# Local attention: normalizing the weighted sum in place of the probabilities

**Profiler page.** The page is one execution under the profiler, slowest core; times in us unless marked ns, Lnnn a source line. Parts: engine busy times, 40 slices in busy tenths (PEclk is TensorE's granted clock), DMA queues, the critical chain, the costliest instruction groups (busy, mean ns, idle before and its releaser), DMA issues. The chain is left out here.

```text
span 505.9 us, 7789 instructions; the slowest of 8 cores (496.7 to 505.9 us)
## 1 busy us (share of the span) xinstructions
PE 385.8 (76%) x2704; PEld 289.0 (57%) x2704; DVE 342.0 (68%) x837; ACT 252.9 (50%) x725; POOL 189.0 (37%) x164
## 2 busy tenths in 40 slices
PE   4888888878979688787965466867578879777785
PEld 4657777655655565545754345644256458454575
DVE  2466667665747566586754699899966964859643
ACT  1332433442346483494836556845333847358461
POOL 1024333300634506436010244465791730916301
PEclk9997999999977989999899698889879998999999
DMA  8930000000000000000000000000000000000000
GB/s 226 327 113 0 2 2 0 2 1 0 1 2 0 2 1 0 1 2 0 2 1 0 1 1 1 0 1 0 1 2 0 1 2 2 0 2 0 1 1 21
DMA packets 1046, 9.14 MB, mean 18 GB/s; under 512 B 112, under 2 KB 112, under 8 KB 752
## 3 DMA queue, kind: packets, MB, share of 16 engines
q1 hardware_dynamic: 1008, 8.65, 5.5%
HBM read 8.39 MB, written 0.26 MB: 17 GB/s over the span
## 5 line engine op out<-in xcount | busy, mean ns | idle before, releaser
L1879 POOL TENSOR_TENSOR loc_qk_sb<-loc_qk_sb,loc_by_sin_sb 128x512 f32<-128x512 f32 x32 | 44.7, 1397 | 74.4 <-DVE loc_by_sin_sb L1734 74.4
L1389 POOL TENSOR_TENSOR ssm_read_sb<-ssm_state_sb,ssm_c_row_sb 128x512 f32<-128x512 f32 x32 | 42.4, 1326 | 52.5 <-ACT ssm_c_row_sb L1368 24.1
L1885 POOL TENSOR_TENSOR loc_inv_norm_sb<-loc_ss_sb,neg_half_sb 128x8 f32<-128x8 f32 x32 | 56.1, 1758 | 13.2 <-DVE loc_ss_sb L1743 12.7
L186 PE MATMUL psum<-pack_first_sb 128*128 128x128 f32 x348 | 50.8, 305 | 6.6 <-DMA pack_first_sb<-pack_first 6.6
L1854 ACT ACTIVATE loc_prob_sb<-psum,loc_neg_top_sb 128x128 f32<-128x128 f32 x128 | 45.2, 382 | 19.2 <-DVE loc_neg_top_sb L1762 18.9
L186 PEld LDWEIGHTS psum<-pack_first_sb 128*128 128x128 f32 x348 | 49.3, 221 | 9.2 <-DMA pack_first_sb<-pack_first 6.6
L1178 PE MATMUL psum<-ssm_read_sb,pack_first_sb 128*128 128x256 f32 x128 | 38.6, 431 | 4.9 <-DVE ssm_gated_sb L1260 2.5
L1752 DVE SCALAR_TENSOR_TENSOR loc_qk_sb<-loc_inv_norm_sb,loc_qk_sb 128x512 f32<-128x512 f32 x32 | 31.7, 1002 | 12.6 <-POOL loc_inv_norm_sb L1885 11.4
L1592 PE MATMUL psum<-pack_loc_sb,loc_hT_sb 128*128 128x512 f32 x64 | 34.5, 651 | 3.5 <-ACT loc_hT_sb L1827 3.5
L1836 ACT ACTIVATE loc_square_sb<-psum 128x512 f32<-128x512 f32 x32 | 19.5, 610 | 24.8 <-DVE loc_by_sin_sb L1734 16.7
L1644 PEld LDWEIGHTS psum<-loc_kT_sb,loc_qT_sb 64*64 64x64 f32 (+1 forms) x512 | 25.4, 171 | 11.0 <-issue 7.5
(11 more groups left out here) (206 smaller groups left out, 930.5 us busy)
## 6 DMA issues: line engine op xcount, KB each, us to landing
pack_loc_sb<-pack_loc SPq DMA_DIRECT2D x1, 4232.0 KB, 27.9
pack_lin_sb<-pack_lin SPq DMA_DIRECT2D x1, 1926.0 KB, 13.6
pack_moe_sb<-pack_moe SPq DMA_DIRECT2D x1, 768.0 KB, 7.8
pack_ssm_sb<-pack_ssm SPq DMA_DIRECT2D x1, 679.0 KB, 29.1
pack_first_sb<-pack_first SPq DMA_DIRECT2D x1, 332.0 KB, 5.4
x_sb<-x SPq DMA_DIRECT2D x1, 256.0 KB, 3.4
out<-x_sb SPq DMA_DIRECT2D x1, 256.0 KB, 2.0
```

The lines of the kernel that those rows point to most:

```text
L186: k.nc.tensor.matmul(out[:, 0:P], k.ident[:], k.ident[:], start=True, stop=True)
L1389: nc.gpsimd.tensor_tensor(read[:, s], state[:, s], c_row[:, s:s + 1, :].broadcast_to([P, C, W]), ALU.mult).then_inc(read_ready, 1)
L1879: nc.gpsimd.tensor_tensor(qk[:, j, half], qk[:, j, half], by_sin[:, j, half], ALU.add)\
L1885: nc.gpsimd.tensor_tensor(inv_norm[:, s, j, of(b)], ss[:, s, j, of(b)], k.neg_half[:, 0:HEADS], ALU.pow)\
```

**Timings so far.**

- time, median of 3 runs: 507.0 us (506.58 to 507.36)
- the profiled execution's own time: 507.64 us
- its span on the slowest core (core 5): 505.9 us
- spans of the 8 cores: 496.7 to 505.9 us
- mean granted TensorE clock of the cores: 0.937 to 0.956 of full speed
- busy, TensorE matmuls: 385.8 us (76%)
- busy, TensorE weight loads (overlap the matmuls): 289.0 us (57%)
- busy, VectorE: 342.0 us (68%)
- busy, ScalarE: 252.9 us (50%)
- busy, GpSimd: 189.0 us (37%)

**Task.**

```python
def local_attention(q, k, v):            # 8 heads of 64, windows of 64 rows
    ...                                  # each window looks at itself and the one before
    sim = jnp.einsum('bhwid,bhwjd->bhwij', bq, bk)
    sim = jnp.where(mask, -jnp.finfo(sim.dtype).max, sim)
    attn = jax.nn.softmax(sim, axis=-1)
    return jnp.einsum('bhwij,bhwjd->bhwid', attn, bv)

def _layer(x, ...):
    h = shift_token(x)
    q, k, v = jnp.split(h @ wqkv, 3, axis=-1)
    q, k = rotary_xpos(l2norm(q) * qs, l2norm(k) * ksc)
    o = local_attention(q, k, v)
    x = x + o @ wo
    h = layernorm(shift_token(x)) @ w1 + b1
    a, g = jnp.split(h, 2, axis=-1)
    return x + a * jax.nn.gelu(g, approximate=False) @ w2 + b2
```

**Change tried.** The probabilities stay undivided; TensorE transposes the exponentials as they are. VectorE inverts the sums of two steps at once (`invert_totals`), GpSimd repeats each inverse sum over the 64 dimensions of its head (`widen_totals`), TensorE transposes that array (`spread_totals`), ScalarE copies the result to SBUF (`copy_totals`), and VectorE multiplies the weighted sum in PSUM by it (`divide`, now once per half). ScalarE's copy of the weighted sum is gone. The order of some steps changes with it, and two new SBUF buffers (`inv_wide`, `inv_T`) are added.

```diff
@@ -1561,6 +1562,7 @@
 
     def score_bank(a): return psum[:, 4 + a, :]
     def o_bank(half): return psum[:, 4 + 2 * half, :]
+    def total_bank(half): return psum[:, 5 + 2 * half, :]
     ATTN = psum[:, 5, 0:SEQ_LEN]
 
 
@@ -1648,7 +1650,7 @@
         last.then_inc(scores_in_psum, 1)
 
     def transpose_prob(pe, l, s, a):
-        pe.wait_ge(prob_ready, STEPS * unit(l, s) + a + 1)
+        pe.wait_ge(exp_ready, STEPS * unit(l, s) + a + 1)
         for g in range(4):
             last = nc.tensor.transpose(score_bank(a)[:, g * P:(g + 1) * P], prob[:, a, g * P:(g + 1) * P], k.ident[:])
         last.then_inc(prob_T_in_psum, 1)
@@ -1669,6 +1671,15 @@
                         prob_T[:, 2 * half + e, 2 * c * P + cols.start:2 * c * P + cols.stop], start=True, stop=True)
         last.then_inc(oT_in_psum, 1)
 
+    def spread_totals(pe, l, s, half):
+
+        n = unit(l, s)
+        pe.wait_ge(inv_wide_ready, 2 * n + half + 1)
+        pe.wait_ge(prob_T_ready, STEPS * n + 2 * half + 2)
+        for g in range(STEPS):
+            last = nc.tensor.transpose(total_bank(half)[:, g * P:(g + 1) * P], inv_wide[:, half, g * P:(g + 1) * P], k.ident[:])
+        last.then_inc(totals_in_psum, 1)
+
     def attention_out(pe, l, s):
         pe.wait_ge(oT_ready, 2 * unit(l, s) + 2)
         for j in range(T):
@@ -1762,15 +1773,20 @@
         nc.vector.tensor_reduce(neg_top[:, a, :], by_row(score_bank(a)), AX.X, ALU.max, negate=True)\
           .then_inc(top_ready, 1)
 
-    def divide(dve, l, s, a):
-
-        i = STEPS * unit(l, s) + a
-        dve.wait_ge(exp_ready, i + 1)
-        nc.vector.reciprocal(inv_total[:, a, :], total[:, a, :]).then_inc(inv_total_ready, 1)
-        dve.wait_ge(inv_total_ready, i + 1)
-        nc.vector.tensor_tensor(by_row(prob[:, a]), by_row(prob[:, a]),
-                                inv_total[:, a, :].unsqueeze(2).broadcast_to([P, STEPS, P]),
-                                ALU.mult).then_inc(prob_ready, 1)
+    def invert_totals(dve, l, s, half):
+
+        dve.wait_ge(exp_ready, STEPS * unit(l, s) + 2 * half + 2)
+        nc.vector.reciprocal(inv_total[:, 2 * half:2 * half + 2, :], total[:, 2 * half:2 * half + 2, :])\
+          .then_inc(inv_total_ready, 1)
+
+    def divide(dve, l, s, half):
+
+        dve.wait_ge(oT_in_psum, 2 * unit(l, s) + half + 1)
+        dve.wait_ge(totals_ready, 2 * unit(l, s) + half + 1)
+        after(dve, attn_in_psum, unit(l, s))
+        nc.vector.tensor_tensor(oT[:, HALF * half:HALF * (half + 1), :],
+                                o_bank(half).rearrange("p (c n) -> p c n", n=SEQ_LEN),
+                                inv_T[:, half].rearrange("p (c n) -> p c n", n=SEQ_LEN), ALU.mult).then_inc(oT_ready, 1)
 
     def add_attention(dve, l, s):
         dve.wait_ge(attn_in_psum, unit(l, s) + 1)
...
@@ -1859,12 +1875,9 @@
         act.wait_ge(prob_T_in_psum, STEPS * unit(l, s) + a + 1)
         nc.scalar.activation(prob_T[:, a, :], score_bank(a), ACT.Copy).then_inc(prob_T_ready, 1)
 
-    def copy_oT(act, l, s, half):
-        act.wait_ge(oT_in_psum, 2 * unit(l, s) + half + 1)
-
-        after(act, attn_in_psum, unit(l, s))
-        nc.scalar.activation(oT[:, HALF * half:HALF * (half + 1), :],
-                             o_bank(half).rearrange("p (c n) -> p c n", n=SEQ_LEN), ACT.Copy).then_inc(oT_ready, 1)
+    def copy_totals(act, l, s, half):
+        act.wait_ge(totals_in_psum, 2 * unit(l, s) + half + 1)
+        nc.scalar.activation(inv_T[:, half], total_bank(half), ACT.Copy).then_inc(totals_ready, 1)
 
     def gate(act, l, s, c):
         act.wait_ge(up_done, C * unit(l, s) + c + 1)
@@ -1884,6 +1897,13 @@
         pool.wait_ge(ss_ready[b], T * unit(l, s) + j + 1)
         nc.gpsimd.tensor_tensor(inv_norm[:, s, j, of(b)], ss[:, s, j, of(b)], k.neg_half[:, 0:HEADS], ALU.pow)\
           .then_inc(inv_norm_ready[b], 1)
+
+    def widen_totals(pool, l, s, half):
+
+        pool.wait_ge(inv_total_ready, 2 * unit(l, s) + half + 1)
+        nc.gpsimd.tensor_copy(inv_wide[:, half].rearrange("p (g e d) -> p e g d", e=2, d=HEAD_DIM),
+                              inv_total[:, 2 * half:2 * half + 2, :].unsqueeze(3).broadcast_to([P, 2, STEPS, HEAD_DIM]))\
+          .then_inc(inv_wide_ready, 1)
 
     def ffn_rstd(pool, l, s):
         pool.wait_ge(f_var_ready, unit(l, s) + 1)
...
                 return k.sbuf(f"{name}{1 if follow else 2}_{n}", shape, FP32, work)
             neg_top = sb("neg_top", [P, STEPS, STEPS])
             total = sb("total", [P, STEPS, STEPS])
             inv_total = sb("inv_total", [P, STEPS, STEPS])
+            inv_wide = sb("inv_wide", [P, 2, 512])
             prob = sb("prob", [P, STEPS, 512])
             prob_T = sb("prob_T", [P, STEPS, 512])
             oT = sb("oT", [P, HP, SEQ_LEN])
+            inv_T = sb("inv_T", [P, 2, 512])
             f_stats = sb("f_stats", [P, SEQS, T, 2 * 6])
             f_mv = sb("f_mv", [P, SEQS, T, 2])
...
@@ -2012,10 +2034,12 @@
                         project(pe, l, 1, 1, KEYS)
                         transpose_prob(pe, l, 0, 2)
                         project_v(pe, l, 1, 0)
+                        transpose_prob(pe, l, 0, 3)
+                        spread_totals(pe, l, 0, 0)
                         weighted(pe, l, 0, 0)
                         project_v(pe, l, 1, 1)
-                        transpose_prob(pe, l, 0, 3)
                         transpose_qk(pe, l, 1, 0, KEYS)
+                        spread_totals(pe, l, 0, 1)
                         weighted(pe, l, 0, 1)
                         transpose_qk(pe, l, 1, 1, KEYS)
                         transpose_qk(pe, l, 1, 0, QUERIES)
@@ -2035,12 +2059,14 @@
                         down(pe, l, 0, 0)
                         down(pe, l, 0, 1)
                         down(pe, l, 0, 2)
+                        spread_totals(pe, l, 1, 0)
                         weighted(pe, l, 1, 0)
-                        if not more and follow:
-                            follow.pe(pe, 3)
+                        spread_totals(pe, l, 1, 1)
                         if more:
                             transpose_rows(pe, l + 1, 0)
                         weighted(pe, l, 1, 1)
+                        if not more and follow:
+                            follow.pe(pe, 3)
                         if more:
                             project(pe, l + 1, 0, 0, KEYS)
                         if not more and follow:
@@ -2094,39 +2120,39 @@
                         row_tops(dve, l, 0, 0)
                         row_tops(dve, l, 0, 1)
                         rotate(dve, l, 1, 0, KEYS)
-                        divide(dve, l, 0, 0)
                         row_tops(dve, l, 0, 2)
-                        divide(dve, l, 0, 1)
                         row_tops(dve, l, 0, 3)
                         head_squares(dve, l, 1, 0, KEYS)
-                        divide(dve, l, 0, 2)
                         rotate(dve, l, 1, 0, QUERIES)
+                        invert_totals(dve, l, 0, 0)
                         unit_norm(dve, l, 1, 0, KEYS)
                         rotate(dve, l, 1, 1, KEYS)
+                        invert_totals(dve, l, 0, 1)
                         head_squares(dve, l, 1, 0, QUERIES)
                         head_squares(dve, l, 1, 1, QUERIES)
+                        divide(dve, l, 0, 0)
                         head_squares(dve, l, 1, 1, KEYS)
-                        divide(dve, l, 0, 3)
                         rotate(dve, l, 1, 1, QUERIES)
+                        divide(dve, l, 0, 1)
                         unit_norm(dve, l, 1, 0, QUERIES)
                         unit_norm(dve, l, 1, 1, KEYS)
+                        add_attention(dve, l, 0)
                         unit_norm(dve, l, 1, 1, QUERIES)
-                        add_attention(dve, l, 0)
                         ffn_statistics(dve, l, 0)
                         row_tops(dve, l, 1, 0)
                         ffn_normalize(dve, l, 0)
                         row_tops(dve, l, 1, 1)
                         row_tops(dve, l, 1, 2)
-                        divide(dve, l, 1, 0)
                         row_tops(dve, l, 1, 3)
                         ffn_affine(dve, l, 0)
-                        divide(dve, l, 1, 1)
-                        divide(dve, l, 1, 2)
-                        divide(dve, l, 1, 3)
+                        invert_totals(dve, l, 1, 0)
                         hidden(dve, l, 0, 0)
                         hidden(dve, l, 0, 1)
                         hidden(dve, l, 0, 2)
+                        invert_totals(dve, l, 1, 1)
+                        divide(dve, l, 1, 0)
                         add_ffn(dve, l, 0)
+                        divide(dve, l, 1, 1)
                         if more:
                             rotate(dve, l + 1, 0, 0, KEYS)
                         if not more:
@@ -2189,11 +2215,11 @@
                         square_qk(act, l, 1, 1, QUERIES)
                         copy_v(act, l, 1, 0)
                         square_qk(act, l, 1, 1, KEYS)
```

(21 more changed lines are left out.)

**After the run.** Slower: a run takes 5.7% more time than it did.

The changed kernel takes 536.4 us (median of 4 runs, 534.9 to 538.7) against 506.8 us for the kernel before beside it: a ratio of 1.057 (95% interval 1.054 to 1.060), 29.6 us slower.

What follows compares the result with a forecast made beforehand. It took the first half's wait chain, VectorE to GpSimd and back, as the bound, plus TensorE's gapless queue in the second. Terms of +2.3 and +0.9 us per layer made 13 us; a third, +4.5, gave 511.5 us (503.5 to 518.5).

Steps and rivals of the forecast that it cites:

- the late query scaling: First half of a layer: the last query scaling moves behind the attention addition and so starts 1.8 us later.
- The sum: All terms together: +2.3 us in a layer's first half, +0.9 us in its second; 3.2 us per layer, 13 in four.
- The output division: Second half: VectorE's output division, about 0.7 us, now precedes the feed-forward addition, for which the row transposes wait.
- 0.8 gained: First half: three divisions of 0.71 us leave VectorE's queue ahead of the last key rotation; about 0.8 us counted as gained.
- 1.3 paid: First half: two GpSimd spreads per sequence, estimated at 0.64 us each, lengthen GpSimd's gapless stretch by 1.3 us together.
- its estimate of 0.9 us a layer: Second half: one division leaves (0.7 us), eight transposes add 0.9, the output division (about 0.7) enters; about +0.9 us.
- a third of the sum: Whole kernel: about a third of 13 us, +4.5 us, because VectorE is relieved of sixteen large operations and waits overlap.

**Why the prediction was wrong in size.**

The direction was right, and the main cause lies in one of the steps that the prediction had seen. It forecast 511.5 us, at most 518.5; the time was 536.4 us, a ratio of 1.057 (1.054 to 1.060). Below, the first half of a layer is the softmax of sequence 0 up to its attention addition, while sequence 1 is projected and rotated; the second half is the softmax of sequence 1, while sequence 0 goes through its feed-forward part.

**The main cause of the 29.6 us is the new order in VectorE's queue, and not the duration of the added work: with all of that work in place and three of VectorE's steps moved back the kernel took 1.018 (1.011 to 1.026) of the time before, and 19.7 us had come back.** One exchange, the last query scaling put behind sequence 0's attention addition, is the likely larger part of it: undoing that alone returned 11.8 us (8.0 to 15.6). The other part is the place of the output divisions: undoing that alone returned 5.2 us (0.7 to 9.6).

1. The step that failed first was to cost the late query scaling by its waiting time alone, 1.8 us in a layer. The wait itself was smaller, 1.3 to 1.4 us in each of the four layers (the stretch from the attention addition to the next scores went from 1.6 to 2.9 or 3.0 us), 5.4 us in all. But undoing the exchange returned 11.8 us. The rest is TensorE's clock: the exchange leaves it nearly idle right ahead of its busiest stretch. In the first layer of the changed kernel it was busy for 0.66 of 2 us there, and then worked for 13 us at a granted clock of 0.50, where the kernel before had 3 us of it. The stretch from those scores to the feed-forward addition took 19.3 and 17.7 us in the first two layers and 15.6 in the others; with the exchange undone it took 15.6 us in all four on six of the eight cores, and 16.5 at most on the others. That is 5.9 us of clock on top of the 5.4 us of waiting, 11.3 in all, close to what came back. The sum had no term for the clock at all. The Trainium skill says of this clock on its page "TensorE: Matmul & The Clock Gate", in "What's actually happening": "the default state is throttled, and activity releases the throttle." The traces here agree in part: the stretches at 0.50 stand behind idle time and 1.00 came back behind work, but in the first layer only after those 13 us, of which TensorE was busy for 12.6.

2. That the clock's part is real was also shown by filling TensorE's three gaps with matmuls that feed nothing: the clock came back to 0.934 to 0.961 (0.937 to 0.956 before the change), and the time fell to 1.044 (1.041 to 1.046), by 6.9 us, although those matmuls made every layer's path longer by themselves (from about 3 to 3.5 us between the attention addition and the next scores). The 22 us that stayed do not measure the waiting: with the three steps of VectorE moved back as well, the same matmuls gave 529.8 us instead of 529.1, so they set the time themselves.

3. The output division was costed as 0.7 us of work in the second half, and its wait in the first half not at all. For the first half, without the late query scaling, the sum had 0.5 us a layer (0.8 gained, 1.3 paid), 2 us in four; on the slowest cores it grew by 10.7 us. There the division stood in VectorE's queue ahead of a squares' sum and a rotation that were ready, and waited for ScalarE's copy at the end of the chain inversion, spread, transposes, copy: 2.1 us of idle time in the first layer, 1.6 in the third. In the second and fourth it stood idle for 1.6 us until the weighted sum, which TensorE makes behind the same transposes. With the spread, the transposes and the copies left out, which leaves the attention unnormalized, 11.1 us came back, mostly in this half; that gain overlaps the one from the order and is not added to it.

4. GpSimd's spread was sized well, 0.64 us estimated and 0.61 measured for each of 16, but its 1.3 us per layer were not simply added to the chain, as the prediction had it. In the third layer the chain no longer runs through GpSimd in the first half, but through the division's wait; in the fourth it runs through one spread, for 0.56 us. The Trainium skill's "GPSIMD Engine Reference", in "Engine selection", puts two-input operations at about twice VectorE's time and those with one input at roughly line-rate. This case agrees: GpSimd's addition of this size took 1.27 us in the median, VectorE's two-input operations of it 0.68, and GpSimd's copy 0.61, so the halving was fair.

5. The second half came out above its estimate of 0.9 us a layer, which is 3.6 us in four: with VectorE's order put back, the stretch to the feed-forward addition is 15.6 us in every layer against 13.5 to 14.5 us before, 1.1 to 2.1 us more, of which 0.5 to 0.8 us are given back up to the next addition in three of the four layers; in the second that stretch grew by 1.3 us. Together that is 5.3 us.

6. Taking a third of the sum was the other wrong step. The full sum was 13 us; waits in one queue were treated as if they overlapped, but those on TensorE's path added up and pulled the clock down with them. The full sum, too, would have fallen short, by more than half.

What stays open is the 9 us (1.8%) that were left with VectorE's order put back. The trace puts 5.8 us of it in the stretch to the feed-forward addition and 1.8 us in the first halves of the layers, where one output projection at a mean granted clock of 0.62 accounts for 1.1; no run took it apart. The steps that moved in the queues of TensorE and ScalarE were not put back by any run. Nor did a run separate how much of the first half's loss in the changed kernel is wait and how much is clock. By the trace of the slowest core the output projection took 3.5, 3.4, 3.2 and 1.95 us in the four layers, at a mean granted clock of 0.53, 0.54, 0.58 and 1.00, against 1.95 before: 4.2 of the 10.7 us.

**What to carry to other kernels.**

Before you move a step in an in-order queue, look at what stands behind it and is ready: an operation at the end of a chain over four engines makes everything behind it wait, and taking work off an engine gains nothing if the queue then stands. Cost a new idle gap of TensorE twice, by its length and by the matmuls behind it at half the clock, and look in the windows' PEclk column at what follows the gap. Fill a gap with matmuls only if it stays longer than they are: 33 of them brought 6.9 us where the clock had fallen, though they overran the gaps, and cost 13.5 us where VectorE's order had already given back most of the clock.

**What the runs showed of the hardware that was not expected.**

The same gap does not always cost the clock. Gaps of 3.1 us ahead of the same transposes were followed by an output projection of 3.0 us in the third layer and of 1.8 us in the fourth, on the same core (by the chain of waits). In the first layer TensorE was idle from 167 to 171 us at a granted clock of 1.00, and the 0.50 showed from 172 us on, when it was at work again.
